# A top-k threshold found by two bits a round, and a first chunk that waits for six weights

**Trace summary.** How to read it: one execution, slowest core, us unless ns; L and a number is a source line. 1 busy time by engine, 2 the same in 40 slices (tenths; PEclk the granted TensorE clock), 3 DMA queues, 4 the chain that set the end, 5 groups by cost and what they waited for, 6 DMA issues and landing times. The chain is left out here.

```text
span 4967.5 us, 78530 instructions
## 1 busy us (share of the span) xinstructions
PE 4393.5 (88%) x24749; PEld 2633.8 (53%) x24749; DVE 3966.3 (80%) x5114; ACT 3325.4 (67%) x5156; POOL 3803.3 (77%) x1388
## 2 busy tenths in 40 slices
PE   7999999999999999999999899999951899999990
PEld 3555555555555555555555555555531566666660
DVE  3999999999999999999999899999968534334325
ACT  4888888888888888888888888888830222222225
POOL 1888888888888888888888888888820466777752
PEclk9999999999999999999999999999975899999995
DMA  1111112211111121211111122111110233333327
GB/s 60 52 61 52 61 53 63 68 61 52 61 52 61 52 63 61 66 54 61 52 58 55 54 69 66 56 61 52 57 44 37 54 72 71 71 74 73 74 49 275
DMA packets 148744, 321.33 MB, mean 65 GB/s; under 512 B 35236, under 2 KB 110052, under 8 KB 127508
## 3 DMA queue, kind: packets, MB, share of 16 engines
q1 hardware_dynamic: 115092, 265.29, 16.3%
q0 software_dynamic: 28672, 34.69, 4.5%
q10 hardware_dynamic: 4608, 16.78, 0.8%
HBM read 245.24 MB, written 71.47 MB: 64 GB/s over the span
## 5 line engine op out<-in xcount | busy, mean ns | idle before, releaser
L920 POOL TENSOR_TENSOR sb_h<-sb_dtu,sb_b_row 128x2048 f32<-128x2048 f32 x512 | 2313.1, 4543 | 306.3 <-PE hT_ps L423 218.0
L784 DVE TENSOR_TENSOR_SCAN sb_h<-da_ps,sb_state,sb_h 128x512 f32<-128x512 f32 x1536 | 1888.7, 1268 | 98.5 <-ACT da_ps L643 92.1
L643 ACT ACTIVATE da_ps<-sb_dt,sb_a_neg 128x512 f32<-128x512 f32 x2050 | 1401.0, 690 | 278.3 <-DVE sb_h L784 266.7
L423 PEld LDWEIGHTS hT_ps<-sb_ident,sb_h 128*128 128x128 f32 x8208 | 922.4, 141 | 1027.7 <-issue 577.5
L423 PE MATMUL hT_ps<-sb_ident,sb_h 128*128 128x128 f32 x8208 | 1214.4, 280 | 144.5 <-ACT sb_chT L653 108.8
L653 ACT ACTIVATE sb_chT<-hT_ps,sb_cT 128x512 f32<-128x512 f32 x1026 | 700.9, 683 | 275.7 <-PE hT_ps L423 275.4
L800 DVE SCALAR_TENSOR_TENSOR sb_yT<-hT_ps,sb_cT,sb_yT 128x512 f32<-128x512 f32 x1026 | 754.5, 735 | 55.1 <-PE hT_ps L423 43.3
L784 DVE TENSOR_TENSOR_SCAN sb_h<-da_ps,sb_h 128x512 f32<-128x512 f32 x512 | 603.4, 1211 | 72.4 <-ACT da_ps L643 59.0
L433 PE MATMUL sum_ps<-sb_chT,sb_ident 64*64 64x512 f32 x4104 | 561.1, 615 | 53.6 <-ACT sb_chT L653 48.1
L357 PE MATMUL f_ps<-sb_u,sb_conv_d 128*128 128x512 f32 x1088 | 537.6, 594 | 1.6 <-ACT sb_uc L586 1.6
L1556 POOL DMA_INDIRECT rows_x<-sb_give,sb_idx x128 | 418.2, 3267 | 72.2 <-issue 41.9
(11 more groups left out here) (171 smaller groups left out, 5169.6 us busy)
## 6 DMA issues: line engine op xcount, KB each, us to landing
sb_b_row<-b_rows SPq DMA_DIRECT2D x130, 1024.0 KB, 4.8
sb_w<-in_W SPq DMA_DIRECT2D x32, 1024.0 KB, 7.0
sb_xT<-in_xT SPq DMA_DIRECT2D x34, 512.0 KB, 3.7
rows_table<-sb_row SPq DMA_DIRECT2D x33, 514.0 KB
sb_xk<-in_x SPq DMA_DIRECT2D x33, 512.0 KB, 4.9
rows_x<-sb_row SPq DMA_DIRECT2D x33, 512.0 KB
sb_x_f<-rows_x SPq DMA_DIRECT2D x32, 512.0 KB, 4.8
out<-sb_out_f ACTq DMA_DIRECT2D x32, 512.0 KB, 5.0
```

The lines of the kernel that those rows point to most:

```text
L423: t = pe.transpose(hT_ps[:, 0 if q in ON_ACT else 1, m * P:(m + 1) * P], h[:, slot, m, q * P:(q + 1) * P], ident[:])
L643: act.activation(da_ps[:, m % 2, :], dt[:, slot, m, :], ACT.Exp, scale=a_neg[:, m, n:n + 1]).then_inc(decayed.sem, 1)
L784: dve.tensor_tensor_scan(h[:, n % 4, m, :], da_ps[:, m % 2, :], h[:, n % 4, m, :], before, ALU.mult, ALU.add).then_inc(scanned.sem, 1)
L920: pool.tensor_tensor(h[:, n % 4], dtu[:, slot], b_row[:, n // GN % 2, n % GN, :].unsqueeze(1).to_broadcast([P, M, CH]), ALU.mult).then_inc ...
```

**Timings so far.**

| what | value |
|---|---|
| median of 3 runs | 4962.48 us (4961.48 to 4966.84) |
| profiled execution | 4969.35 us, span 4967.5 us, mean granted clock 0.961 |
| busy share PE, DVE, ACT, POOL | 88%, 80%, 67%, 77% |
| last chunk's logits stored / logits loaded and first count begins | 3674.38 / 3685.72 us |
| search ends, count above the threshold begins | 3799.50 us |
| VectorE, 2048 float32: scan 4.48, tensor_tensor 2.29, scalar_tensor_tensor 2.35, copy to bf16 1.22 | us each |
| VectorE, 2048 int32, tensor_scalar | 1.23 us |
| ScalarE, 2048 float32 in SBUF (L591, L632) / 512 (L626) | 1.91 us / 0.55 us |
| ScalarE function table load | 1.28 us |
| issue of d_param's load, the sixth weight / of rb_row's, the last | 3.98 / 8.72 us |
| last of VectorE's clearing at the start (L843) | 9.15 us, takes 0.91 |
| first work of the loop on GpSimd (L920) | 79.52 us |

**Task.**

```python
def _L0_attn_ref(x, W_in, conv_w, conv_b, W_x, W_dt, b_dt, A_log, D_param, W_out):
    proj = x @ W_in
    u, z = jnp.split(proj, 2, axis=-1)
    uc = jax.nn.silu(_causal_depthwise_conv(u, conv_w, conv_b))
    xdbc = uc @ W_x
    dt_r, Bm, Cm = jnp.split(xdbc, [DT_RANK, DT_RANK + D_STATE], axis=-1)
    dt = jax.nn.softplus(dt_r @ W_dt + b_dt)
    A = -jnp.exp(A_log)
    y = _selective_scan(uc, dt, A, Bm, Cm, D_param)
    y = y * jax.nn.silu(z)
    return y @ W_out

def _L0_ffn_ref(x, norm_weight, router_weight, router_bias, fc1_weight, fc1_bias, fc2_weight, fc2_bias):
    ...
    capacity = max(1, math.ceil(CAP_FACTOR * n_tokens / n_experts))
    top_k = min(capacity, n_tokens)
    ...
    xn = xf / rms * norm_weight
    logits = xn @ router_weight.T + router_bias
    probs = jax.nn.softmax(logits, axis=-1)
    _, idx = jax.lax.top_k(logits.T, top_k)
    xe = xn[idx]
    h = jnp.einsum('ecd,efd->ecf', xe, fc1_weight) + fc1_bias[:, None, :]
    h = jax.nn.gelu(h, approximate=False)
    y = jnp.einsum('ecf,edf->ecd', h, fc2_weight) + fc2_bias[:, None, :]
    gates = jnp.take_along_axis(probs.T, idx, axis=1)
    ...
x = _layernorm(x + _L0_attn_ref(x, ...), axis=-1)
x = _layernorm(x + _L0_ffn_ref(x, ...), axis=-1)
```

**Patch.** In the first phase the weights' loads are split over two semaphores. The first six (input projection, identity, taps, two biases and the skip factor) count on one of their own; the first projection of u, the diagonals and the first copies on ScalarE wait for that one alone. The convolution waits for the diagonals, and the x projection for the other seven. The exponents of A are made on ScalarE after the first silu instead of at the start.

In the search, the logits are first turned to integers that order as they do, and split in an upper and a lower half of 16 bits, each held as exact float32. Each of 16 rounds settles two bits: three candidates are tried. VectorE counts the whole row against the first and 768 elements against the second; ScalarE sums signs over the other 1280 elements for the second and over the whole row for the third. Three accumulated products on TensorE make totals less limits, VectorE counts how many are not negative, and makes the next candidates. The loops are unrolled.

```diff
@@ -181,7 +181,7 @@
         def front(name, j=0):
             return f_ps[:, bank_of[name, j], :]
 
-        weights_in, set_up, a_ready = sem("weights_in"), sem("set_up"), sem("a_ready")
+        early_in, weights_in, set_up, a_ready = sem("early_in"), sem("weights_in"), sem("set_up"), sem("a_ready")
         waited, pool_waited, sp_waited = sem("waited"), sem("pool_waited"), sem("sp_waited")
         pe_waited = sem("pe_waited")
         xT_in, xk_in, stored = signal("xT_in", 16), signal("xk_in", 16), signal("stored", 48, 1)
@@ -231,15 +231,16 @@
             (ident[:], d["ident"]),
             (conv_w[:], d["conv_w"].rearrange("(m p) k -> p m k", p=P)),
             (conv_b[:], d["conv_b"]), (b_dt[:], d["b_dt"]), (d_par[:], d["D_param"]),
-            (a_neg[:], d["A_log"].rearrange("(m p) n -> p m n", p=P)),
             (w_x[:], d["W_x"].rearrange("(k p) n -> p k n", p=P)),
             (w_dt[DP:DP + R, :], d["W_dt"]),
+            (a_neg[:], d["A_log"].rearrange("(m p) n -> p m n", p=P)),
             (w_out[:], d["W_out"].rearrange("(k p) n -> p k n", p=P)),
             (w_r[:], d["W_r"].rearrange("(k p) n -> p k n", p=P)),
             (nw_col[:], d["nw_col"]),
             (rb_row[:], d["rb_rows"]),
         )
-        all_weights = 16 * len(weights)
+        EARLY = 6
+        early_weights, late_weights = 16 * EARLY, 16 * (len(weights) - EARLY)
         block = ctx.enter_context(nc.Block())
 
 
@@ -284,8 +285,8 @@
                              lgT[:]).then_inc(stored.sem, 16)
 
             load_xT(first, 0)
-            for dst, src in weights:
-                sp.dma_start(dst, src).then_inc(weights_in, 16)
+            for k, (dst, src) in enumerate(weights):
+                sp.dma_start(dst, src).then_inc(early_in if k < EARLY else weights_in, 16)
             load_xT(first + 1, 1)
             sp.wait_ge(set_up, 3)
             store_b(first, 0)
@@ -472,14 +473,15 @@
                 out = bank("logits", c, 0, [(l_read, c, None)])
                 pe.transpose(out[:, 0:P], lg_wide[:], ident[:]).then_inc(lt_made.sem, 1)
 
-            pe.wait_ge(weights_in, all_weights)
-            pe.wait_ge(set_up, 3)
+            pe.wait_ge(early_in, early_weights)
             for m in range(M):
                 for k in range(KD):
                     project_u(first, 0, m, k)
+            pe.wait_ge(set_up, 3)
             for m in range(M):
                 for k in range(TAPS):
                     convolve(first, m, k)
+            pe.wait_ge(weights_in, late_weights)
             for m in range(M):
                 project_x(first, 0, m)
             turn_c(first)
@@ -677,18 +679,20 @@
                 lt_made.wait_ge(act, c)
                 act.activation(lgT[:], front("logits")[0:Q * E, 0:P], ACT.Copy).then_inc(lt_copied.sem, 1)
 
-            act.wait_ge(weights_in, all_weights)
-            act.activation(a_neg[:], a_neg[:], ACT.Exp).then_inc(a_ready, 1)
-            act.wait_ge(a_ready, 1)
-            act.activation(a_neg[:], a_neg[:], ACT.Copy, scale=-1.0).then_inc(a_ready, 1)
-            act.wait_ge(a_ready, 2)
-            act.wait_ge(set_up, 3)
+            act.wait_ge(early_in, early_weights)
+            act.wait_ge(set_up, 1)
             put_halo(first, True)
             for m in range(M):
                 copy_u(first, m)
             for m in range(M):
                 copy_conv(first, 0, m)
             silu_uc(first, 0)
+            act.wait_ge(weights_in, late_weights)
+            act.activation(a_neg[:], a_neg[:], ACT.Exp).then_inc(a_ready, 1)
+            act.wait_ge(a_ready, 1)
+            act.activation(a_neg[:], a_neg[:], ACT.Copy, scale=-1.0).then_inc(a_ready, 1)
+            act.wait_ge(a_ready, 2)
+            act.wait_ge(set_up, 3)
             copy_x(first)
             copy_c(first, 0)
             for m in range(M):
@@ -843,7 +847,7 @@
             dve.memset(sum_ps[:], 0.0).then_inc(set_up, 1)
             for sig in with_credit:
                 dve.sem_inc(sig.sem, sig.credit)
-            dve.wait_ge(weights_in, all_weights)
+            dve.wait_ge(early_in, early_weights)
             for m in range(M):
                 for k in range(TAPS):
                     dve.tensor_scalar(conv_d[:, m, k, :], ident[:], conv_w[:, m, k:k + 1], None, ALU.mult)
@@ -1025,8 +1029,11 @@
 
             lg = sb2("lg_all", [P, TJ])
             above = sb2("above", [P, TJ])
...
-            key, cand, rest = sb2("key", [P, 1], I32), sb2("cand", [P, 1], I32), sb2("rest_key", [P, 1], I32)
-            bit = sb2("bit", [P, 2], I32)
-            take = sb2("take", [P, 1], I32)
+            cands, low_cands = sb2("cands", [P, 4]), sb2("low_cands", [P, 4])
+            ways, offs = sb2("ways", [P, 4]), sb2("offs", [P, 4])
+            strides, ahead = sb2("strides", [P, 4]), sb2("ahead", [P, 4])
+            passed, passes = sb2("passed", [P, 4]), sb2("passes", [P, 1])
+            base, found = sb2("base", [P, 1]), sb2("found", [P, 2])
+            found_i = sb2("found_i", [P, 2], I32)
+            key, mask = sb2("key", [P, 1], I32), sb2("mask", [P, 1], I32)
+            limits = sb2("limits", [P, 3])
+            at_least, sign_sums = sb2("at_least", [P, 3]), sb2("sign_sums", [P, 3])
+            twice = sb2("twice", [P, P])
             counts = sb2("counts", [P, 2])
             before_n = sb2("before_n", [P, 2])
             need = sb2("need", [P, 1])
@@ -1048,10 +1062,12 @@
                 sem2("tk_in"), sem2("tk_set"), sem2("key_ops"), sem2("counted"), sem2("totalled"),
                 sem2("cut_ops"), sem2("listed"))
             cut_made, cut_copied = sem2("cut_made"), sem2("cut_copied")
...
+            ROUNDS, HALF = 16, 8
+            SPL = 3 * TJ // 8
+            UNIT = [65536.0] * HALF + [1.0] * HALF
+            STEP = [4.0 ** (HALF - 1 - r % HALF) * UNIT[r] for r in range(ROUNDS)]
             GRP = min(NB, 8)
 
             with nc.Block() as block:
@@ -1063,66 +1079,93 @@
 
                 @block.vector
                 def _(dve):
...
+                    ops = 0
+
+                    def done(op):
+                        nonlocal ops
+                        op.then_inc(key_ops, 1)
+                        ops += 1
+                        return ops
+
+                    def first_cands(tile, low, r):
+                        for k, (way, off) in enumerate(((1, 1), (1, 2), (-1, 2), (-1, 3))):
+                            value = way * (low + off * STEP[r]) - min(way, 0) * UNIT[r] / 2
+                            op = dve.memset(tile[:, k:k + 1], value)
+                        return op
+
+                    first_cands(cands, -2.0 ** 31, 0)
+                    for k, (way, off) in enumerate(((1, 1), (1, 2), (-1, 2), (-1, 3))):
+                        dve.memset(ways[:, k:k + 1], float(way))
+                        dve.memset(offs[:, k:k + 1], float(way * off))
+                    for k, counted_by_sign in enumerate((0, TJ - SPL, TJ)):
+                        dve.memset(limits[:, k:k + 1], float(counted_by_sign) - 2.0 * K / J)
+                    dve.memset(at_least[:], 0.0)
+                    dve.memset(sign_sums[:], 0.0)
                     dve.memset(one[:], 1.0)
...
+                    first_cands(low_cands, 0.0, HALF).then_inc(tries_set, 1)
+                    dve.wait_ge(tries_set, 1)
                     dve.wait_ge(tk_in, 80)
...
+                    bits = lg[:].bitcast(I32)
+                    dve.tensor_scalar(twice[:], same[:], 2.0, None, ALU.mult).then_inc(tries_set, 1)
+                    n = done(dve.tensor_scalar(half_i[:], bits, 31, 0x7fffffff, ALU.arith_shift_right, ALU.bitwise_and))
+                    dve.wait_ge(key_ops, n)
+                    n = done(dve.tensor_tensor(key_i[:], bits, half_i[:], ALU.bitwise_xor))
+                    dve.wait_ge(key_ops, n)
+                    n = done(dve.tensor_scalar(half_i[:], key_i[:], -65536, None, ALU.bitwise_and))
+                    dve.wait_ge(key_ops, n)
+                    dve.tensor_copy(upper[:], half_i[:]).then_inc(cands_made, 1)
+                    n = done(dve.tensor_scalar(key_i[:], key_i[:], 65535, None, ALU.bitwise_and))
+                    dve.wait_ge(key_ops, n)
+                    n = done(dve.tensor_copy(lower[:], key_i[:]))
+                    dve.wait_ge(key_ops, n)
+                    dve.wait_ge(cands_made, 1)
+
+                    for r in range(ROUNDS):
+                        source = upper if r < HALF else lower
+                        now = cands if r < HALF else low_cands
+                        dve.tensor_scalar(above[:], source[:], now[:, 0:1], 0.0, ALU.is_ge, ALU.add,
+                                          accum_out=at_least[:, 0:1])
+                        dve.tensor_scalar(n_above[:, 0:SPL], source[:, 0:SPL], now[:, 1:2], 0.0, ALU.is_ge, ALU.add,
+                                          accum_out=at_least[:, 1:2]).then_inc(counted, 1)
+                        if r % HALF == HALF - 1:
```

(85 more changed lines are left out.)

**Outcome.** The edit saved 0.57% of the run time.

The changed kernel takes 4933.77 us (median of 4 runs, 4932.21 to 4934.61), the kernel before 4961.98 us (median of 4, 4960.33 to 4966.84): a ratio of 0.9943, with a 95% interval from 0.9928 to 0.9957, or 28.2 us less. The profiled execution took 4933.96 us, with a span of 4932.0 us and a mean granted clock of 0.963 (0.961 before).

What follows compares the result with a forecast made beforehand. Two serial stretches, the run up to the first chunk and the threshold search, were taken to set the end directly. 4962.5 - 15.6 (search) - 8.5 (start) = 4938.4, say 4939 us, range 4929 to 4950 us.

Steps and rivals of the forecast that it cites:

- 15.6 us for the search: Threshold search: expected to fall from 113.8 us to 98 us, a gain of 15.6 us.
- 8.5 us for the start: Run up to the first chunk: earlier projection and convolution plus one table load off the chain, together 8.5 us.
- a round of 5.4 us: Search: one new round trying three candidates takes 5.4 us, and sixteen take 86 us.
- three products and the read (1.47 expected): Search round: TensorE's three products take about 1.47 us, after 0.62 us for one and 1.05 us for two.
- the next candidates (0.55 expected): End of a search round: 0.55 us together with 0.13 us handover for passing and the next candidates.
- The keys: Operations around the search rounds: six key steps, near 8.8 us with gaps.
- TensorE's products end after ScalarE's sums have come: Search round: products start after VectorE's 3.21 us count and end after ScalarE's sums, at about 3.7 us.
- The strongest way to no gain: Search: each round costs 1.5 us more, in ScalarE's sum reads and fetching unrolled code; eats 24 us, giving 4963 us.
- the early weights: Start: six early weights in near 8.5 us, so projection and convolution start 7.5 us earlier.
- the diagonals were ready: Start: diagonals made from about 10.1 to 14.1 us, ready before the convolution.
- The two terms: Start: projection and convolution 7.5 us earlier, and one 1.28 us table load off the chain; together entered as 8.5 us.
- takes one 1.28 us load off the chain: Start: exponents' work hides behind the x projection and leaves the Exp table loaded, taking a 1.28 us load off.

**Why the prediction was right in the whole, and which term was too small.**

The forecast was 4939 us (4929 to 4950) and the time is 4933.77 us, faster as expected. The main cause is that the change shortens two serial stretches, the search for the threshold and the start up to the first chunk, that no other work overlaps. With the new search alone the kernel took 4951.62 us instead of 4966.19 us on the same chip, 14.6 us less; with the new start alone 4952.25 us, 13.9 us less. Together that is 28.5 us, and the whole change gives 28.2 us. The forecast gain was 15.6 us for the search and 8.5 us for the start. In the changed kernel's trace the search gives 17.5 us and the start 11.8 us by the end of the loop's first pass; what came on top at the start came from TensorE's clock, of which the forecast said nothing.

The search was forecast at 98 us and takes 96.3 us, instead of 113.8 us. The sum held term by term: a round of 5.4 us was expected and 5.29 us measured, namely 3.21 us for VectorE's counts of 2048 and 768 elements, 0.13 us of handover, 1.48 us for three products and the read (1.47 expected), and 0.47 us for the next candidates (0.55 expected). The keys took 8.6 us (3671.10 to 3679.74) for 8.8 expected. It was said that TensorE's products end after ScalarE's sums have come, so that ScalarE sets nothing. That is shown: with the limits' product issued ahead of the count a round takes 4.86 us, 0.43 us less, though ScalarE works as before. It was also implicit that the gain hangs on ScalarE's share. With all three candidates counted by VectorE (one run) a round takes 8.46 us and the search 146.9 us, 33 us more than before the change, and the kernel 4987.27 us. Two bits a round save handovers, about 1.2 us for each round saved, and pay with three counts instead of one; the change gains because 3328 of the 6144 elements go to an engine that was otherwise idle.

The strongest way to no gain was said to be 1.5 us more in each round, from ScalarE's reads of its sums and from the unrolled code. The reads take 0.18 us each and end 0.79 us before TensorE needs them, and the rounds of the unrolled code follow each other at 5.29 us, with nothing added.

At the start the early weights were expected near 8.5 us and TensorE begins at 8.61 us, 7.5 us earlier; the diagonals were ready at 13.9 us, before the convolution at 18.9 us. The two terms, 7.5 us and 1.28 us, make 8.8 us, and were entered as 8.5 us. The step that was mis-sized is the moved exponents: "takes one 1.28 us load off the chain". Alone, on the kernel before, they bring GpSimd's first work 1.44 us earlier but chunk 0's logits (a copy near the end of the loop's first pass) 6.4 us earlier, at 210.1 against 216.5 us. With the whole new start alone chunk 0's logits come 12.5 us earlier, not 8.5 us.

The other 5 us are TensorE's granted clock. In the kernel before the engine sat idle for 3.48 us until ScalarE, with a table load more to do, had caught up. Then the clock stood at 0.50 from 69.5 to 76.3 us, and once more from 107.0 to 110.4 us: 10.2 us at half speed, which would cost 5.1 us, an estimate. With the load off the chain the idle time is 2.08 us and the granted clock stays at 1.00 from 62.7 to 120 us. Four products of the projection take 1.99 us instead of 3.78 us. The pattern holds in all eight traces, one for each kernel. The two falls are there in the three kernels that keep the load on the chain (the one before, the one with only the search changed, and the one with only the waits for the weights split), where 3.48 to 3.71 us of idle time stand ahead of these products and chunk 0's logits follow GpSimd's first work by 136.9 to 137.3 us. They are in none of the five that do not keep it, where the idle time is 1.83 to 2.08 us and the logits follow by 132.0 us in every one. Why the second fall goes with the first is not shown: no run separated them, and the idle time ahead of it is 2.02 us with the fall and without.

The Trainium skill, in "TensorE: Matmul & The Clock Gate", section "What's actually happening", says that the array runs at 1.2 GHz by default and that activity releases it to 2.4 GHz. The trace agrees on the two levels: the stretches have 0.50 or 1.00, and the same products ran at 0.50 behind 3.48 us of idle time and at 1.00 behind 2.08 us. The Trainium skill, in "ScalarE: Activation LUTs", section "What ACT_TABLE_LOAD costs", gives about 1283 ns for the load and some 1380 ns more for a drain. The load is 1.28 us here too, but the second part is not seen: in the kernel before one load begins at 60.58 us and the exponentials behind it at 61.87 us. The measurement decides: the load costs the chain 1.3 us directly.

The 7.5 us of the earlier projection did not all arrive, a second step that the forecast lacked. With the waits split but the table load kept on the chain, chunk 0's logits come 4.7 us earlier, 0.5 us of added work included. Up to 63 us that kernel has 17.0 us at the lower clock where the kernel before has 10.2 us, and its x projection takes 6.66 us instead of 5.23 us. In the changed kernel, too, the first work of GpSimd comes only 6.85 us earlier. So of the 8.8 us the clock took back some 2 us and then gave 5 us, which makes the 11.8 us seen in the changed kernel. The forecast had neither, and that the time still fell in its range owes something to their opposite signs.

The two parts of the start give 6.4 + 4.7 = 11.1 us in their traces, near the 12.5 us of both. Their measured times are smaller: 3.7 us less with the exponents moved (1.0 to 10.4 us less) and 2.6 us less with the waits split (8.9 us less to 1.0 us more), 6.3 us together against 13.9 us for the whole new start. The intervals allow the traces' split, but the times alone do not show it, and whether every execution of these kernels has the clock of the one that was traced is open.

**What to carry to other kernels.**

When a serial search is made wider, price the round as the longest engine's counts plus the queue behind them, and count a gain only if the added candidates go to an engine that has room. A product that does not need what its engine waits for, like that of the limits here, belongs ahead of the wait: it was worth 0.43 us a round. In a stretch where engines wait for each other, a saved microsecond on ScalarE can decide whether TensorE's next products run at the lower or the higher clock, so read the idle time ahead of TensorE and the granted clock behind it before pricing a small saving there. The idle time alone is not enough: behind 2.02 us the x projection ran at 0.50 in one kernel and at 1.00 in another.

**What was not expected of the hardware.**

- A table load of 1.28 us, taken off a chain, gave 6.4 us near the end of the loop's first pass in the trace, since 10.2 us at the lower clock went with it. The measured time fell by 3.7 us (1.0 to 10.4 us).
- The places where the clock falls at the start repeat from kernel to kernel: the kernel before had 0.50 from 69.5 to 76.3 us and from 107.0 to 110.4 us, and the kernel with only the waits split, 5 us ahead, from 64.4 to 71.2 us and from 102.0 to 105.4 us, over the same products.
- A pass of signs over 2048 elements with a sum took ScalarE 2.00 us and its read 0.18 us, while VectorE's count of as many took 2.35 us. The count took 2.35 us on bf16 as on float32, where a copy from float32 to bf16 took 1.22 us.
